# The last token group's rows reach the first two experts by products with a 0/1 matrix, and the last but one group is placed inside the loop

## The chip, the cores and the metric

The kernel runs on one core of one Trainium2 chip. The metric is the device time of one execution in microseconds, a median over runs. A core has TensorE (PE in the profile, with its weight loads as PEld), VectorE (DVE), ScalarE (ACT), GpSimd (POOL) and SyncE (SP, which here only issues DMAs). Each engine works through its own program in order, and the engines wait for each other on semaphores.

## The reference, cut to what matters

One block of attention, a layer norm, and a top-1 mixture of 32 experts on 8192 tokens of 256 values:

```python
Q = sign(x * sign(bv_q)); K = sign(x * sign(bv_k)); V = x * sign(bv_v)   # 4 batches of 2048 tokens
attn = where(causal, sigmoid(4 * (Q @ K.T) / 16), 0)
x1 = layernorm(x + attn @ V)
top1 = argmax(softmax(x1 @ w_router)); gate = its probability
pos = (how many earlier tokens chose the same expert); accepted = pos < 320
slot = where(accepted, top1 * 320 + pos, none)
buf[slot] = x1                                 # 32 experts x 320 rows
y = (silu(buf @ w_gate) * (buf @ w_up)) @ w_down
out = layernorm(x1 + where(accepted, gate * y[slot], 0))
```

## The kernel before, in words

The work has two phases. In the first, the 8192 tokens are taken in 16 groups of 512 (4 batches of 4 groups; a group is 4 tiles of 128 tokens). A batch is a loop of 40 steps; in each step TensorE makes a tile of scores, ScalarE takes its sigmoid twice (into a rounded "high" part and a full copy), VectorE subtracts the two to a "low" part (`low`, L1202), and TensorE adds the products with the values. Tables at the file's head say at which step k of a batch a group's other work is issued on each engine: for instance `PLACE` (VectorE turns counts into slots) and `GATE` (the gate value, in two parts). Group 14 is the third group of the last batch, group 15 the fourth; group 15's own work can only start when the loop is over.

A finished group is normalised (`rstd` on POOL, `normalise` on ScalarE and VectorE, into `xrow`), turned by TensorE, routed (`router`, `pick`, `counts`, `place`), and its 4 tiles of rows (256 values, the gate and the token's number) are scattered by POOL to `expert_rows` in HBM, at the rows in `slot`: `scatter` (L542), one indirect DMA per tile.

In the second phase each expert's 320 rows come back: SP loads 256 of them into `xs[e]` (`load_xs`) and the last 64 of two experts into one tile (`load_rest`), TensorE turns them into PSUM (`turn_x`), ScalarE copies them to the rounded `x_h`, VectorE makes the low part `x_l` (`low_x`), and TensorE multiplies with the split weights `w_h`, `w_l` (`gate_up`, `down`). ScalarE and VectorE prepare the weights (`high_weights`, `low_weights`). `turn(R, n)` is an expert's turn on each engine; for expert 0 TensorE's order is `gate_up(0,0)`, `turn_x(1)`, `gate_up(0,1)`. VectorE's `combine` multiplies by the gate and adds the token's row, and the rows are scattered to the output.

The two phases meet in this order. On POOL:

```python
rstd(last + 3, 1)            # group 15's root
scatter(last + 2, 0)         # group 14's rows
...
token_numbers(last + 3, 1)
scatter(last + 3, 1)         # group 15's rows
rows_alone(last + 3, 2 * B - 1, 1)
```

On SP all of these rows must have landed (`scattered`) before the first `load_xs`. TensorE, which has nothing to do meanwhile, runs products that nobody reads (`keep_warm`): 22 behind the loop, 6, and 49 behind the counts. VectorE places group 14 (L1374) and closes its gate (L1380) behind the loop, and splits the weights of experts 0 and 1 once all rows are scattered (L1392 to L1394). The rows that did not reach an expert are also written to the output (`store_alone`, 512 KB a group); ScalarE waits for the last such store (`alone_out`, L863) ahead of its `turn(0, 2)`, since it then overwrites the buffer.

## Time and profile before

| | |
|---|---|
| time, median of 3 runs | 536.95 us (536.78 to 537.89) |
| the profiled execution's own time | 540.78 us |
| its span | 539.1 us |
| PE busy | 516.2 us (96%) |
| DVE, ACT, POOL busy | 407.4, 378.9, 377.6 us |
| mean granted TensorE clock | 0.994 of full speed |

The span is what the profiler saw from the first to the last instruction; times of single instructions below are counted from the span's start. PE's busy time also holds the products that nobody reads.

### The profile page before, as it was taken

To read this page: it belongs to the slowest core of one execution; us is meant where nothing else is said; L and a number is where in the kernel's file an instruction comes from. 1 tells how busy PE (TensorE), PEld (TensorE's weight loads), DVE (VectorE), ACT (ScalarE), POOL (GpSimd) and SP (SyncE) were. 2 spreads that over 40 slices of the span, in tenths; PEclk is the share of its full clock that TensorE was granted. 3 is DMA by queue.
4 is the path that set the end of the run, shared out by engine and by line. 5 is a ranking of instruction groups with operands and counts; after the bars stand their busy time and mean duration, and the time that the engine had idled before them with its cause. 6 is when DMAs were issued, how large, how long until landed. Compare 5 with 4: busy or idle time off the path is not lost.

```text
span 539.1 us, 12188 instructions
## 1 busy us (share of the span) xinstructions
PE 516.2 (96%) x4021; PEld 457.1 (85%) x4021; DVE 407.4 (76%) x1031; ACT 378.9 (70%) x774; POOL 377.6 (70%) x497
## 2 busy tenths in 40 slices
PE   6999999999999999999999988999999999999992
PEld 5889898898888898988989747999988999999981
DVE  4884877876878948688766636888888888888873
ACT  5886968868878879688786513677767667777752
POOL 4647867776879688777775270577777777787776
PEclk9999999999999999999999999999999999999997
DMA  7995332263332433338741016477586666776211
GB/s 253 374 356 181 87 99 61 79 177 101 109 84 80 124 108 79 91 49 274 229 171 62 2 44 157 125 232 216 179 257 195 198 198 208 220 234 191 76 41 51
DMA packets 91919, 81.54 MB, mean 151 GB/s; under 512 B 31642, under 2 KB 83082, under 8 KB 91856
## 3 DMA queue, kind: packets, MB, share of 16 engines
q1 hardware_dynamic: 84320, 66.38, 41.7%
q0 software_dynamic: 6912, 14.30, 7.7%
q8 instruction: 33, 0.54, 0.4%
q14 instruction: 30, 0.25, 0.2%
q10 hardware_dynamic: 624, 0.07, 0.1%
HBM read 44.33 MB, written 37.90 MB: 153 GB/s over the span
## 4 chain that ended last, share of the span: by engine, by line
PE 86%; DVE 3%; issue 3%; POOL 3%; DMA 2%; ACT 1%; SPq 0%; ACTq 0%; DVEq 0%; POOLq 0%
PE ps L932 11%; PE ps L934 11%; PE ps L933 11%; PE ps L910 10%; PE ps L1096 8%; PE ps L1104 7%; PE ps L1097 7%; PE ps L1122 5%; PE ps L1130 3%; PE ps L1069 3%; PE ps L951 2%; PE ps L964 2%; PE ps L1119 1%; PE ps L1121 1%; PE ps L1120 1%
## 5 line engine op out<-in xcount | busy, mean ns | idle before, releaser
L932 PE MATMUL ps<-v_hl,hl_ring 128*128 128x256 f32 x544 | 178.2, 328 | 1.6 <-DVE xs L1209 1.4
L933 PE MATMUL ps<-v_hl,hl_ring 128*128 128x256 f32 x544 | 153.3, 282 | 0.0
L934 PE MATMUL ps<-v_hl,hl_ring 128*128 128x256 f32 x544 | 153.1, 281 | 0.0
L932 PEld LDWEIGHTS ps<-v_hl,hl_ring 128*128 128x128 f32 x544 | 103.3, 190 | 17.6 <-DVE xs L1209 2.1
L1202 DVE TENSOR_TENSOR hl_ring<-ps,hl_ring 128x512 fp32r<-128x512 f32 (+3 forms) x160 | 94.1, 602 | 21.3 <-ACT ps L705 14.9
L933 PEld LDWEIGHTS ps<-v_hl,hl_ring 128*128 128x128 f32 x544 | 103.4, 190 | 2.7
L703 ACT ACTIVATE hl_ring<-ps 128x512 fp32r<-128x512 f32 (+3 forms) x160 | 86.2, 539 | 24.3 <-PE ps L910 24.0
L934 PEld LDWEIGHTS ps<-v_hl,hl_ring 128*128 128x128 f32 x544 | 103.1, 190 | 0.0
L705 ACT ACTIVATE ps<-ps 128x512 f32<-128x512 f32 (+3 forms) x160 | 87.4, 547 | 0.0
L910 PE MATMUL ps<-q_t,k_t 128*128 128x512 bf16 (+3 forms) x320 | 85.0, 349 | 0.2 <-DVE hl_ring L1202 0.2
L542 POOL DMA_INDIRECT expert_rows<-xrow,slot x64 | 64.4, 1007 | 29.4 <-issue 23.2
L1096 PE MATMUL ps<-hl_ring,v_hl 128*128 128x320 f32 x256 | 80.8, 328 | 0.3 <-DVE hl_ring L1473 0.3
L1097 PE MATMUL ps<-hl_ring,v_hl 128*128 128x320 f32 x256 | 76.0, 309 | 0.0
L626 POOL DMA_INDIRECT out_dram<-alone,ids x55 | 61.5, 1118 | 19.5 <-issue 17.4
L826 ACT ACTIVATE a_buf<-ps 128x320 f32<-128x320 f32 x64 | 27.9, 437 | 43.1 <-PE ps L1104 24.2
L1096 PEld LDWEIGHTS ps<-hl_ring,v_hl 128*128 128x128 f32 x256 | 48.1, 188 | 7.0 <-issue 6.5
L1308 DVE TENSOR_TENSOR v_hl<-xall,v_hl 128x1280 fp32r<-128x1280 f32 x32 | 47.9, 1498 | 7.1 <-issue 7.1
L1097 PEld LDWEIGHTS ps<-hl_ring,v_hl 128*128 128x128 f32 x256 | 48.1, 188 | 0.4
L1104 PE MATMUL ps<-hl_ring,v_hl 128*128 128x320 f32 x256 | 47.9, 309 | 0.0
L495 POOL TENSOR_TENSOR v_hl<-z,v_hl 128x1024 fp32r<-128x1024 f32 x15 | 36.0, 2398 | 12.0 <-ACT v_hl L695 12.0
L741 ACT ACTIVATE v_hl<-xall 128x1280 fp32r<-128x1280 f32 x32 | 40.5, 1264 | 0.2 <-PE ps L934 0.2
L1104 PEld LDWEIGHTS ps<-hl_ring,v_hl 128*128 128x128 f32 x256 | 40.2, 188 | 0.0
(170 smaller groups left out, 1104.4 us busy)
## 6 DMA issues: line engine op xcount, KB each, us to landing
expert_rows<-xs SPq DMA_DIRECT2D x40, 258.0 KB, 5.8
xs<-expert_rows SPq DMA_DIRECT2D x32, 258.0 KB, 2.8
out_dram<-alone SPq DMA_DIRECT2D x16, 512.0 KB
xall<-in_L_ffn_w_gate_dram SPq DMA_DIRECT2D x32, 256.0 KB
xall<-in_L_ffn_w_up_dram SPq DMA_DIRECT2D x32, 256.0 KB
xall<-in_L_ffn_w_down_dram SPq DMA_DIRECT2D x32, 256.0 KB
xall<-in_L_attn_x_dram SPq DMA_DIRECT2D x15, 512.0 KB, 5.6
xs<-expert_rows SPq DMA_DIRECT2D x31, 64.5 KB, 3.4
```

The lines of the kernel that those rows point to most:

```text
L542: g_.indirect_dma_start(out=buf_rows, out_offset=bass.IndirectOffsetOnAxis(ap=slot[:, par, i:i + 1], axis=0), in_=xrow[:, par, i, :], in_o ...
L626: g_.indirect_dma_start(out=out_rows, out_offset=bass.IndirectOffsetOnAxis(ap=ids[:, e % NIDS, t:t + 1], axis=0), in_=o_s[e % 3][:, t, :], ...
L703: s_.activation(hl_ring[:, 0, k % WRING, lo:GQ], ps[:, k % SB, lo:GQ], ACT.Sigmoid, scale=0.25)\
L705: s_.activation(ps[:, k % SB, lo:GQ], ps[:, k % SB, lo:GQ], ACT.Sigmoid, scale=0.25)\
L910: last = mm(o, k_t[:, c, j * P:(j + 1) * P], q_t[:, g, c, lo:GQ], start=(c == 0 and not diag), stop=(c == DC - 1), skip_group_check=diag)
L932: mm(o, ah, v_hl[:, 0, j, :], start=(j == 0 and i % 2 == 0), stop=False, skip_group_check=True)
L933: mm(o, ah, v_hl[:, 1, j, :], start=False, stop=False, skip_group_check=True)
L934: last = mm(o, al, v_hl[:, 0, j, :], start=False, stop=(j == GT * g + i), skip_group_check=True)
L1096: mm(o, wh, xh[:, c, :], start=(c == 0), stop=False)
L1097: mm(o, wl, xh[:, c, :], start=False, stop=False)
L1104: last = mm(o, wh, xl[:, c, :], start=False, stop=(c == DC - 1))
L1202: v_.tensor_tensor(hl_ring[:, 1, r, lo:GQ], ps[:, k % SB, lo:GQ], hl_ring[:, 0, r, lo:GQ].bitcast(F32), ALU.subtract).then_inc(al_ready, 1)
```

## The change

Five things are done.

1. **Group 14 is placed in the loop.** VectorE's `place` moves from behind the loop to step 37 and its gate to steps 35 and 37. POOL scatters three of group 14's tiles, then computes the first half of group 15's root (as far as the normalised rows need it), scatters the fourth tile, and computes the second half.
2. **Weights earlier.** The splitting of expert 0's weights moves into the loop (ScalarE step 34, VectorE step 33); expert 1's high part stays at ScalarE's step 36 of the loop and its low part is made on POOL ahead of the scatters of group 14.
3. **The rows of groups 0 to 14** for experts 0 and 1 are loaded (`base_in`: 256 + 64 + 64 rows, then 256) when group 14 has landed and ahead of group 15's scatter, and are turned to PSUM by products with the identity that leave the sum open (`early_rows`, 10 tiles).
4. **The rows of group 15** are added to these sums: VectorE compares each of group 15's tokens' slots with the slots of expert 0's 384 and expert 1's 256 columns, which gives a matrix of ones and zeros (`hits`, 8 tiles), and TensorE multiplies the high and the low part of group 15's normalised rows (`last_h` by ScalarE, `last_l` by POOL) by it (`last_rows`, 16 + 16 products).
5. **The orders behind it.** POOL's scatter of group 15 waits for `base_in`. SP then loads `xs[2]`, `xs[0]`, the rests, `xs[1]`, `xs[3]` and puts the last `store_alone` behind all of them. Of the 49 unread products 2 stay. TensorE runs both halves of expert 0's `gate_up` and the first of expert 1's ahead of `down(0)` and `turn_x(2)`.

The core of the diff:

```diff
-SUM = {... 3: (40, 41)}
+SUM = {... 3: (40, 40)}
+PLACE_LAST = 37
+GATE_LAST = (35, 37)
...
# SP
-            for par in range(2):
-                sp.wait_ge(scattered[par], 16 * GT * B * NG // 2)
+            sp.wait_ge(scattered[0], 16 * GT * B * NG // 2)
+            sp.wait_ge(scattered[1], 16 * GT * (B * NG // 2 - 1))
+            for e in range(2):
+                if e == 1:
+                    sp.wait_ge(x1_ready, x1_by_act(last + NG - 1, GT))
+                    sp.wait_ge(x1_late, GT // 2)
+                sp.dma_start(xs[:, e, 0:CFULL, :], buf_rows[e * CAP:e * CAP + CFULL * P, :]
+                             .rearrange("(i p) w -> p i w", p=P)).then_inc(base_in[e], 16)
+                if e == 0:
+                    for h in range(2):
+                        sp.dma_start(xs[h * CREST:(h + 1) * CREST, 0, CFULL, :],
+                                     buf_rows[h * CAP + CFULL * P:(h + 1) * CAP, :]).then_inc(base_in[0], 16)
+            sp.wait_ge(scattered[1], 16 * GT * B * NG // 2)
+            load_xs(2)
+            sp.wait_ge(xs_turned, 2)
             load_xs(0)
...
# POOL
-            rstd(last + 3, 1)
-            scatter(last + 2, 0)
+            pool.wait_ge(gate_step, 3 * (last + 2) + 2)
+            pool.wait_ge(wh_ready, 2)
+            g_.tensor_tensor(w_l[:, 1, :, :], raw[:, 1, 0:WK, :], w_h[:, 1, :, :].bitcast(F32), ALU.subtract)                .then_inc(wl_ready, 1)
+            scatter(last + 2, 0, range(GT - 1))
+            first_root(last + 3)
+            scatter(last + 2, 0, range(GT - 1, GT))
+            second_root(last + 3)
             pool.wait_ge(x1_ready, x1_by_act(last + 3, GT))
             pool.wait_ge(x1_late, GT // 2)
+            pool.wait_ge(last_high, 1)
+            g_.tensor_tensor(last_l, xrow[:, 1, :, 0:D], last_h.bitcast(F32), ALU.subtract).then_inc(last_low, 1)
             token_numbers(last + 3, 1)
+            pool.wait_ge(base_in[0], 48)
+            pool.wait_ge(base_in[1], 16)
             scatter(last + 3, 1)
...
# PE
-            keep_warm(49)
+            keep_warm(2, bank=3)
...
+            def early_rows(e):
+                pe.wait_ge(base_in[e], 48 if e == 0 else 16)
+                for c in range(DC):
+                    for t in range(CT if e == 0 else CFULL):
+                        mm(turned_tile(e, t, c), xs[:, e, t, c * P:(c + 1) * P], ident[:, :],
+                           start=(t == 0 and (e == 0 or c == 0)), stop=False, skip_group_check=True)
+            def last_rows(e, hits):
+                for i in range(GT):
+                    pe.wait_ge(hit_ready, e * GT + i + 1)
+                    for rows in (last_h, last_l):
+                        for c in range(DC):
+                            o = ps[:, c, 0:W0] if e == 0 else ps[:, M1, c * W1:(c + 1) * W1]
+                            last = mm(o, rows[:, i, c * P:(c + 1) * P], hits[:, i, :], start=False,
...
# DVE, behind the loop
-            place(G - 1, 0)
...
-            gate(G - 1, 0, 1)
...
+            for hits, at, w in ((hits_0, 0, W0), (hits_1, W0, W1)):
+                for i in range(GT):
+                    v_.tensor_scalar(hits[:, i, :], slot_of[:, at:at + w], slot_f[:, i:i + 1], None, ALU.is_equal)\
+                        .then_inc(hit_ready, 1)
```

How this stands in the engines' programs, at three places. First TensorE, from the last count product (L982 before, L1047 after) to the first expert product (L1096, L1161). Before:

```order
L982 MATMUL ps<-hot,onesb 128x128
L886 MATMUL ps<-q_t,onesb 128x512 x49
L1069 MATMUL ps<-ident,xs 128x128 x4
L1074 MATMUL ps<-ident,xs 128x128 x2
L886 MATMUL ps<-q_t,onesb 128x512 x2
L1096 MATMUL ps<-hl_ring,v_hl 128x320
```

After:

```order
L1047 MATMUL ps<-hot,onesb 128x128
L951 MATMUL ps<-q_t,onesb 128x512 x2
L1217 MATMUL ps<-ident,xs 128x128 x10
L1227 MATMUL ps<-v_hl,hl_ring 128x384 x16
L1227 MATMUL ps<-v_hl,hl_ring 128x256 x16
L1161 MATMUL ps<-hl_ring,v_hl 128x320
```

The six transposes of expert 0 have become ten products that serve experts 0 and 1, and 32 products with the 0/1 matrix stand behind them.

Second POOL, from the end of the loop's work to the last scatter. `small` is the root's scratch, L542 (before) and L587 (after) the scatters. Before, groups 14 and 15:

```order
L507 TENSOR_SCALAR small<-mv 128x4
L508 TENSOR_TENSOR small<-mv,mone 128x4
L510 TENSOR_TENSOR small<-small,mhalf 128x4
L512 TENSOR_TENSOR small<-small 128x4
L513 TENSOR_TENSOR small<-mv,small 128x4
L515 TENSOR_TENSOR small<-small 128x4
L517 TENSOR_SCALAR small<-small 128x4
L519 TENSOR_TENSOR small<-small,mhalf 128x4
L542 DMA expert_rows<-xrow,slot 10240x258 x4
L532 COPY xrow<-tok 128x4
L534 TENSOR_SCALAR tok<-tok 128x4
L542 DMA expert_rows<-xrow,slot 10240x258 x4
```

After, as far as `last_l`; the two token-number rows and the four scatters of group 15 follow it:

```order
L683 TENSOR_TENSOR v_hl<-xall,v_hl 128x1280
L587 DMA expert_rows<-xrow,slot 10240x258 x3
L548 TENSOR_SCALAR small<-mv 128x4
L549 TENSOR_TENSOR small<-mv,mone 128x4
L551 TENSOR_TENSOR small<-small,mhalf 128x4
L553 TENSOR_TENSOR small<-small 128x4
L587 DMA expert_rows<-xrow,slot 10240x258
L558 TENSOR_TENSOR small<-mv,small 128x4
L560 TENSOR_TENSOR small<-small 128x4
L562 TENSOR_SCALAR small<-small 128x4
L564 TENSOR_TENSOR small<-small,mhalf 128x4
L691 TENSOR_TENSOR hl_ring<-xrow,hl_ring 128x1024
```

Three of group 14's four scatters now stand ahead of the root, and one in its middle.

Third SP's queue of DMAs, from the last rows scattered to the ids of the first experts (L398 before, L422 after). Before:

```order
L392 DMA xs<-expert_rows 128x2x258
L423 DMA xs<-expert_rows 64x258
L392 DMA xs<-expert_rows 128x2x258
L348 DMA out_dram<-alone 128x4x256
L392 DMA xs<-expert_rows 128x2x258
L410 DMA xs<-expert_rows 64x258 x2
L392 DMA xs<-expert_rows 128x2x258
L410 DMA xs<-expert_rows 64x258 x4
L398 DMA ids<-expert_rows 128x2x1 x2
```

After, with the four `base_in` loads (L451, L455) at its head:

```order
L451 DMA xs<-expert_rows 128x2x258
L455 DMA xs<-expert_rows 64x258 x2
L451 DMA xs<-expert_rows 128x2x258
L416 DMA xs<-expert_rows 128x2x258 x2
L434 DMA xs<-expert_rows 64x258 x2
L416 DMA xs<-expert_rows 128x2x258
L434 DMA xs<-expert_rows 64x258 x2
L416 DMA xs<-expert_rows 128x2x258
L434 DMA xs<-expert_rows 64x258 x4
L372 DMA out_dram<-alone 128x4x256
L422 DMA ids<-expert_rows 128x2x1 x2
```

The store (L348, L372) has moved from behind three loads to behind twelve.

## Rows read from the trace of the kernel before

**Rows 1.** Busy time by stretch: start:end, length, engines, granted clock, DMA share, GB/s.

```profile
303.20:315.20 12.00, 10.24 (x67) 4.72 (x66) 8.17 (x35) 3.76 (x7) 7.84 (x14) 1.00 0.06 19
346.00:520.00 174.00, 174.00 (x1200) 159.57 (x1199) 150.96 (x349) 123.21 (x238) 130.38 (x180) 1.00 0.65 195
532.00:534.00 2.00, 0.00 (x0) 0.00 (x0) 0.00 (x0) 0.40 (x1) 1.39 (x3) 0.61 0.18 66
```

**Rows 2.** Chain that ended last, pieces between 319 and 329: start, us, what.

```profile
322.34 0.37 SPq L392
...
322.75 3.74 DMA xs<-expert_rows
...
326.53 0.45 PE ps L1074 x2
...
327.70 0.39 PE ps L1096
...
328.38 0.15 PE ps L1097
```

**Rows 3.** Timeline of POOL: start, us, instruction, idle before and releaser.

```profile
305.72 0.22 POOL L507 TENSOR_SCALAR small<-mv 128x4 f32<-128x4 f32 x1 [11.54 <-DVE mv L1224]
...
307.31 0.20 POOL L512 TENSOR_TENSOR small<-small 128x4 f32<-128x4 f32 x1
...
316.06 1.07 POOL L542 DMA_INDIRECT expert_rows<-xrow,slot  x1 [0.91 <-issue]
...
319.99 0.97 POOL L542 DMA_INDIRECT expert_rows<-xrow,slot  x1 [0.30 <-issue]
```

**Rows 4.** Timeline of PE behind the counts.

```profile
313.85 10.74 PE L886 MATMUL ps<-q_t,onesb 128*128 128x512 bf16 x49
```

**Rows 5.** Timeline of DVE from the loop's end to the last slots.

```profile
302.35 0.69 DVE L1209 TENSOR_TENSOR xs<-ps,xall 128x512 f32<-128x512 f32 x1 [1.66 <-PE ps L934]
...
305.71 0.42 DVE L1257 TENSOR_REDUCE hot<-hot 128x32 bf16<-128x160 bf16 x1
...
315.03 0.16 DVE L1301 SCALAR_TENSOR_TENSOR slot<-rt,ps 128x4 uint32<-128x4 f32 x1
```

**Rows 6.** Single lines: ns min/median/max, first and last start, form.

```profile
L495 POOL TENSOR_TENSOR v_hl<-z,v_hl x15: 2375/2397/2434, 19.2 to 281.8; 128x1024 fp32r<-128x1024 f32 x15
...
L695 ACT ACTIVATE v_hl<-z x15: 1044/1055/1082, 18.1 to 275.4; 128x1024 fp32r<-128x1024 f32 x15
...
L1378 DVE TENSOR_SCALAR xrow<-xs,mv,small x2: 409/410/411, 307.3 to 307.6; 128x256 f32<-128x256 f32 x2
```

**Rows 7.** Timeline of ACT: expert 1's second silu.

```profile
337.70 0.44 ACT L826 ACTIVATE a_buf<-ps 128x320 f32<-128x320 f32 x1 [2.15 <-PE ps L1104]
```

**Rows 8.** Timeline of SP's DMA issues.

```profile
287.72 0.37 SPq L348 DMA_DIRECT2D out_dram<-alone  x1
...
327.56 2.40 SPq L410 DMA_DIRECT2D xs<-expert_rows  x4
...
334.63 1.12 SPq L404 DMA_DIRECT2D ids<-expert_rows  x2
```

**Rows 9.** Busy time by half microsecond behind the store issued at 287.72.

```profile
290.00:290.50 0.50, 0.50 (x16) 0.19 (x6) 0.19 (x1) 0.01 (x1) 0.34 (x1) 1.00 0.36 113
```

**Rows 10.** Timelines of DVE and PE: what the turn of expert 2 hands to `down`.

```profile
345.05 0.47 DVE L1414 TENSOR_TENSOR act_h<-a_buf,ps 128x320 f32<-128x320 f32 x1
...
346.59 0.36 PE L1119 MATMUL ps<-v_hl,act_r 128*128 128x256 f32 x1
```

**Rows 11.** Timelines of POOL and DVE where an indirect DMA meets a DVE instruction.

```profile
220.26 0.97 POOL L542 DMA_INDIRECT expert_rows<-xrow,slot  x1 [0.30 <-issue]
220.36 0.34 DVE L1191 TENSOR_SCALAR k_t<-q_t,qk_sgn 128x512 bf16<-128x512 bf16 x1
...
347.09 1.48 DVE L1308 TENSOR_TENSOR v_hl<-xall,v_hl 128x1280 fp32r<-128x1280 f32 x1
347.46 2.10 POOL L626 DMA_INDIRECT out_dram<-alone,ids  x1 [0.60 <-issue]
```

More of the change, by code:

```diff
@@ L430, in _ @@
             load_rest(3)
+            store_alone(last + NG - 1, (NG - 1) % 2)
             for e in range(U):
@@ L535, in token_numbers, with scatter @@
                 atleast(pool, tok_step, G * 2 + 2, settle=True)
-            def scatter(G, par):
+            def scatter(G, par, tiles=range(GT)):
                 atleast(pool, gate_ready, G + 1, settle=True)
                 atleast(pool, slot_ready, G + 1, settle=True)
-                for i in range(GT):
+                for i in tiles:
                     g_.indirect_dma_start(
@@ L850, in turn @@
                 silu(R, n, 0)
-                if ahead:
+                if ahead and R * U + n >= 1:
                     high_x(R, n + 1)
@@ L1334, in batch @@
                             row_statistics((b - 1) * NG + g, 0, g % 2)
+                    if last and k == NS - 7:
+                        low_weights(0, 0)
                     for g in (3, 0, 1, 2):
@@ L1342, in batch @@
                             pick(G, k - PICK[g])
-                        late = last and g == NG - 2
-                        if k == PLACE[g] and not late:
+                        early = last and g == NG - 2
+                        if k == (PLACE_LAST if early else PLACE[g]):
                             place(G, g % 2)
                         for part in range(2):
-                            if k == GATE[g][part] and not (late and part == 1):
+                            if k == (GATE_LAST if early else GATE[g])[part]:
                                 gate(G, g % 2, part)
@@ L1460, in turn @@
                     low_weights(R, n + 1)
-                if ahead:
+                if ahead and R * U + n >= 1:
                     low_x(R, n + 1)
```

88 lines of the change are left out of this document (63 added, 25 removed).

## The prediction

> **What bounds the kernel now.** I read the busy times by stretch first. From 346 to 520 us, with 28 of the 32 experts, TensorE is busy for all 174.00 us at full clock, while VectorE has 151 and ScalarE 123 [rows 1]. So a microsecond by which the experts start earlier is a microsecond off the end, as long as nothing else starves TensorE. The change edits the seam between the phases, and there TensorE's busy time misleads: from 313.85 it runs 49 products that nobody reads, 10.74 us of them [rows 4].
>
> So I read the chain that ended last, from 319 to 329. It goes over no unread product. It ends: POOL's last scatter of group 15 (issued 319.99 to 320.96 [rows 3]), SP's first load at 322.34, a load issued at 322.75 that needs 3.74 us, two transposes, and at 327.70 the first expert product [rows 2]. I call that last moment the start of the experts. Ahead of it POOL's timeline shows the real queue. The root of group 15 begins at 305.72, when VectorE's statistics are there (POOL had sat idle for 11.54 us until then), and the scatter of group 15 begins at 316.06 [rows 3], 0.87 us behind VectorE's slots, which are written at 315.03 to 315.19 [rows 5]. From the slots to the start of the experts pass 12.5 us: a scatter to HBM, a load back, a transpose. The change takes this round trip off the path for experts 0 and 1.
>
> **The change part by part.** The sum is made against the profiled execution, 540.78 us with a span of 539.1; that is 3.83 above the median of 536.95, and I carry the difference over to the median.
>
> *Placing group 14 in the loop.* This adds eight small VectorE instructions, the longest of them 0.42 us and the slot one 0.16 [rows 5], together at most 1.7 us, ahead of two subtractions of the loop. What hides them is that VectorE sits idle for 1.66 us at the loop's end, waiting for TensorE's products [rows 5]; without that cover they would cost up to 1.7. Price 0.
>
> *POOL.* It has 11.54 idle us ahead of the root. Into them go expert 1's low weights, 1280 columns at 2.40 us for 1024 [rows 6], so 3.0 us, and three scatters, each 0.97 with 0.30 between them [rows 3], behind a first issue of 0.91, so 4.5 us. They must end by 305.72, so group 14's slots are wanted by 301.2. VectorE's idle time begins at 300.69, so the slots lie between about 300 and, if all of it fell behind the subtractions, 302.4. I take no delay.
>
> *The fourth scatter and the early load.* Its predecessor, the root's first half, ends at 307.51 (the product at 307.31 plus 0.20). An indirect DMA took 0.91 to begin behind a semaphore and 1.07 to run, so 309.5. SP moved 1.38 after the end of the last scatter before (320.96 to 322.34), so the first of four early loads goes at 310.9. The next ones follow by 0.41 and 0.60 (2.40 for four [rows 8]), so the third goes at 311.9 and the fourth at 312.5. To land they need between 2.8 us (the store issued at 287.72 [rows 8] has moved its 512 KB by about 290.5; traffic is down to 113 GB/s in the half microsecond before [rows 9]) and the 3.74 of the load at 322.75, which had a store and other loads around it. I take 3.3: expert 0's rows are there at 315.2, expert 1's at 315.8.
>
> *TensorE from there.* Early products: the two transposes at 326.53 took 0.45, so 0.22 a tile; ten tiles cost 1.35 for expert 0 and 0.9 for expert 1, so they run from 315.2 to 317.4. No row here shows a full-precision product of this shape with the identity; between 0.1 and 0.45 a tile (one taking the time of the pair) it is 1.0 to 4.5 in all, and I keep the transpose's price. The 0/1 products: a 320-column product takes 0.15 [rows 2], so 0.18 for 384 and 0.12 for 256 columns: 16 x 0.18 + 16 x 0.12 = 4.8, to 322.2. The 0/1 matrix itself: VectorE starts it 0.15 behind the old slot time, at 315.3; a 256-column compare costs about 0.41 and a 384-column one at most 0.61 [rows 6]. Four of the latter and four of the former end by 319.4, and each is there before TensorE asks for it (the first at 317.4, one each 0.7, then one each 0.5). ScalarE's copy of group 15's rows (1024 columns, 1.06 [rows 6]) stands in front of the logits copy; even if all of it went onto the slots, they would come at 316.3, still ahead of 317.4. POOL's low part (2.40) ends near 314. Both are hidden by the early load, and without that cover would cost their 1.06 and nothing.
>
> *Start of the experts.* Before, 0.72 us went by between the last transpose's end (326.98) and the first product; those copies now lie beside expert 1's 16 products, which take 1.9. So the experts start at 322.2 in place of 327.70: **5.5 us earlier**.
>
> *What is late next.* POOL now holds the scatter of group 15 until the early loads have landed (315.8), so it begins at 316.7 and not 316.06, and SP is released at 323.0. Queued behind that wait are group 15's rows for every other expert. (a) Expert 2's load goes first and lands by 326.7; TensorE wants it three half-turns and a `down` behind 322.2, later than 329. (b) The 512 KB store goes behind twelve loads, which took 7.6 us before (322.34 to 329.96 [rows 8]): issued at 330.6, landed at 333.4. ScalarE waits for it behind expert 1's second silu, which ended at 338.14 [rows 7] and now ends at 332.6, so ScalarE stands for 0.8 us. Its delay reaches TensorE through VectorE's product for expert 2, which ends at 345.52 while `down` takes it at 346.59 [rows 10]: 1.07 us of slack hide it. (c) The reload of slot 0 for expert 4 stands behind all id loads, which ended at 335.75 [rows 8]; that is now about 336.9, and with 3.3 us it lands at 340.2. It is used just ahead of the old 346.59, now 341.1, so it is just in time. Price of (a) to (c): 0, with almost no room.
>
> *Sum:* 540.78 - 5.5 = 535.3 for a profiled execution, and **531.5** for the median.
>
> *A rule against the change.* While POOL's indirect DMA at 220.26 ran, a VectorE tensor-scalar at 220.36 took its normal 0.34, and the DMA its normal 0.97; but where a 1.48 us VectorE subtraction was already running at 347.09, the DMA issued at 347.46 took 2.10 [rows 11]. So a running VectorE instruction holds the DMA's start, not the reverse. [...]
>
> **The rivals.**
>
> 1. *The store comes late.* For it: it has moved from behind three loads to behind twelve. Against: the loads' bytes are mostly through when it is issued. If it needs 5.0 instead of 2.8, ScalarE stands 3.0 us, 1.9 of it past the slack: the gain is 3.6, 533.4 us. An id load that delays expert 4's rows by as much gives the same.
> 2. *Compares and scatters take turns.* If each compare that is left at 316.7 (six of eight) waits for a scatter of 0.97 and its gap of 0.30, four of them go by 321.8 and the last ends near 322.6; its products end at 323.1: the gain is 4.6, 532.4. If instead each scatter waits 0.6 for a compare, SP is released 2.4 later and the store then costs 2.1: the gain is 3.4.
> 3. *POOL late.* If group 14's slots come at 302.4, the root moves by 1.2 us, and with it all that follows: the gain is 4.3, 532.7. For it: the slots' latest moment lies behind 301.2; against: the step at which they are placed has two subtractions behind it.
> [...]
> 5. *It does nothing*, because expert 2 or 4 then waits for the same round trip: 536.9. Against: 7 us of experts 0 and 1 lie in front of the first of these waits.
>
> **How the numbers follow.** Chances: forecast 0.66, rivals 0.12, 0.10, 0.06, 0.04, 0.02. The forecast's own range is 530.0 to 532.9 (landing times of 2.8 or 3.74 are worth 0.5 either way, the early products 1.0 better or, at double price, some 1 to 2 worse). The range of 8 in 10 takes in rivals 1 to 3 and the bound of the early products, and reaches 1.9 below the forecast for an early landing together with cheap products: 529.6 to 534.0. About 0.2% (1.1 us) is what a measurement of this kernel can tell from no change. Forecast and rivals 1 to 3 are faster by more: 0.94; rival 5 the same, 0.02; rival 4 slower, 0.04.
>
> **What would show it in the profile after.** The first expert product near 322.2; the early loads issued from 310.9 and the ten early products ending near 317.4; 32 products of 0.18 and 0.12 us in one row behind them; clock 1.00 throughout; group 15's scatter beginning near 316.7 at 0.97 each; ScalarE standing for about 0.8 us for the store, and TensorE without a wait of over 0.3 us between 322 and 346. I am wrong if group 15's root begins later than 305.9 (rival 3), if a compare or a scatter takes over 0.7 or 1.3 us (rival 2), if `down` of expert 2 waits for VectorE (rival 1), or if the clock shows less than 1.00 between 314 and 325 (rival 4).

## The result, and the profile after

The changed kernel takes 542.45 us (median of 6 runs, 542.28 to 543.18) where the kernel before took 537.29 beside it: a ratio of 1.0100 (95% interval 1.0089 to 1.0111), so 5.2 us **slower**. The prediction was 531.5 us, about 5.5 below the 536.95 that it started from. The profiled execution took 542.28 us with a span of 540.6.

At the seam the parts that the sum names stand in one row, earlier than forecast. TensorE's timeline (start, us, engine, line, instruction, count, idle before):

```profile
312.51 2.39 PE L1217 MATMUL ps<-ident,xs 128*128 128x128 f32 x20
314.66 4.93 PE L1227 MATMUL ps<-v_hl,hl_ring 128*128 128x384 f32 x32
319.43 0.31 PE L1161 MATMUL ps<-hl_ring,v_hl 128*128 128x320 f32 x1
```

The first expert product starts at 319.43, against 327.70 [rows 2]. From there to the span's end, though, the kernel before needed 211.4 us and this one needs 221.2. So the loss is not at the seam but in the experts, at full clock. Busy time from 346 to 520 us, in the columns of [rows 1], where the kernel before had TensorE busy for all 174.00:

```profile
346.00:520.00 174.00, 168.98 (x1143) 152.10 (x1142) 144.81 (x332) 114.86 (x226) 134.99 (x172) 1.00 0.62 183
```

The waits from 346 to 530 (what waited for what: us in total, times, longest):

```profile
ACT alone L908 <- POOL zrs L662: 37.0, 19, 3.1
...
DVE act_h L1513 <- ACT a_buf L890: 22.4, 14, 2.5
...
PE ps L1184 <- issue: 7.0, 14, 1.9
```

ScalarE stands for POOL's norm, VectorE for ScalarE's silu, and TensorE's `down` (L1184) for VectorE: the last row names no releaser, and the rows of the ring below show it by their times. It is not a single delay. The starts of ScalarE's weight copy (L803 here) serve to time the loop, and from 349.68 on every pair of experts takes 13.04 us (one takes 14.01; no run explains that one). Here 349.68 to 362.74 is one pair, and 349.68 to 507.12 is twelve:

```profile
349.68 1.27 ACT L803 ACTIVATE v_hl<-xall 128x1280 fp32r<-128x1280 f32 x1
...
362.74 1.27 ACT L803 ACTIVATE v_hl<-xall 128x1280 fp32r<-128x1280 f32 x1
...
507.12 1.26 ACT L803 ACTIVATE v_hl<-xall 128x1280 fp32r<-128x1280 f32 x1
```

In the kernel before a pair takes 12.50 in each of 14 pairs, and TensorE is full. There 344.79 to 357.29 is one pair, and 344.79 to 494.79 is twelve:

```profile
344.79 1.26 ACT L741 ACTIVATE v_hl<-xall 128x1280 fp32r<-128x1280 f32 x1
...
357.29 1.26 ACT L741 ACTIVATE v_hl<-xall 128x1280 fp32r<-128x1280 f32 x1
...
494.79 1.26 ACT L741 ACTIVATE v_hl<-xall 128x1280 fp32r<-128x1280 f32 x1
```

These two steady paces are called the fast rhythm (12.50 us a pair) and the slow rhythm (13.04) from here on.

One period of the slow rhythm shows a ring of waits:

```profile
407.19 1.59 ACT L908 ACTIVATE o_third<-z,zrs 128x256 f32<-128x256 f32 x3 [2.08 <-POOL zrs L662]
...
408.69 0.41 ACT L890 ACTIVATE a_buf<-ps 128x320 f32<-128x320 f32 x1
...
409.13 0.49 DVE L1513 TENSOR_TENSOR act_h<-a_buf,ps 128x320 f32<-128x320 f32 x1 [1.48 <-ACT a_buf L890]
...
409.71 0.36 PE L1184 MATMUL ps<-v_hl,act_r 128*128 128x256 f32 x1 [0.30 <-issue]
...
410.19 0.30 DVE L1554 BATCH_NORM_AGGREGATE zmv<-zst 128x2 f32<-128x6 f32 x2
...
410.61 0.49 DVE L1510 TENSOR_TENSOR ps<-a_buf,ps 128x320 f32<-128x320 f32 x1
...
411.01 1.48 DVE L1403 TENSOR_TENSOR v_hl<-xall,v_hl 128x1280 fp32r<-128x1280 f32 x1
411.06 2.03 POOL L659 TENSOR_TENSOR zrs<-zrs,mhalf 128x2 f32<-128x2 f32 x1
...
413.39 1.09 ACT L908 ACTIVATE alone<-z,zrs 128x256 f32<-128x256 f32 x2 [1.76 <-POOL zrs L662]
...
414.53 0.44 ACT L890 ACTIVATE a_buf<-ps 128x320 f32<-128x320 f32 x1
...
415.72 0.47 DVE L1513 TENSOR_TENSOR act_h<-a_buf,ps 128x320 f32<-128x320 f32 x1
...
417.17 1.54 DVE L1403 TENSOR_TENSOR v_hl<-xall,v_hl 128x1280 fp32r<-128x1280 f32 x1
...
417.60 1.19 POOL L656 TENSOR_SCALAR zrs<-zmv 128x3 f32<-128x3 f32 x1
...
420.23 1.59 ACT L908 ACTIVATE alone<-z,zrs 128x256 f32<-128x256 f32 x3 [2.08 <-POOL zrs L662]
```

ScalarE's norm of three tiles (L908) has stood 2.08 us for POOL. The second silu (L890) is queued behind that norm in ScalarE's turn, VectorE's second product (L1513) has waited 1.48 us for the silu, and `down` starts 0.09 us behind the end of that product. VectorE is late now, so its next first product for the hidden tile (L1510) follows its statistics at once, and the subtract on the weights (L1403) starts 0.05 us ahead of POOL's power (L659). The power takes 2.03 us in 14 of the 16 turns with two tiles; the first of them, at 331.88, took 0.72, and in the kernel before all 16 take 0.73. That makes POOL's norm late, and ScalarE stands 1.76 us for it. In the other turn of the pair POOL's first step (L656) falls behind the subtract in the same way (417.60 against 417.17) and takes 1.19 us, where it takes 0.23 with no subtract running (338.79 in e7_shift), and at 420.23, 13.04 us behind the first row, ScalarE has stood 2.08 us again.

Where it starts is in POOL's timeline, at its first output scatter:

```profile
331.88 0.72 POOL L659 TENSOR_TENSOR zrs<-zrs,mhalf 128x2 f32<-128x2 f32 x1
332.68 0.20 POOL L662 TENSOR_TENSOR zrs<-zrs 128x2 f32<-128x2 f32 x1
338.15 1.11 POOL L675 DMA_INDIRECT out_dram<-alone,ids  x1 [5.27 <-issue]
339.28 1.28 POOL L656 TENSOR_SCALAR zrs<-zmv 128x3 f32<-128x3 f32 x1
...
340.80 0.88 POOL L659 TENSOR_TENSOR zrs<-zrs,mhalf 128x3 f32<-128x3 f32 x1
```

and in ScalarE's:

```profile
331.46 1.27 ACT L803 ACTIVATE v_hl<-xall 128x1280 fp32r<-128x1280 f32 x1 [2.13 <-DMA out_dram<-alone]
...
334.01 1.09 ACT L908 ACTIVATE alone<-z,zrs 128x256 f32<-128x256 f32 x2
...
342.00 1.59 ACT L908 ACTIVATE alone<-z,zrs 128x256 f32<-128x256 f32 x3 [2.39 <-POOL zrs L662]
```

The scatter stores the row that ScalarE's norm begins at 334.01, and starts 4.14 us behind that beginning; in the kernel before this is 1.54:

```profile
341.91 1.09 ACT L844 ACTIVATE alone<-z,zrs 128x256 f32<-128x256 f32 x2 [0.95 <-POOL zrs L613]
...
343.45 1.11 POOL L626 DMA_INDIRECT out_dram<-alone,ids  x1 [1.57 <-ACT alone L844]
```

"Issue" says only that no releaser is seen. The next norm is queued behind the scatter, and ScalarE stands 2.39 us for it. ScalarE had also stood 2.13 us for the store, the wait of which rival 1 warns. So there are two candidates for the kick, the delay that starts the slow rhythm: the store and the scatter. A third is the new order of the first turns.

### The profile page after: what moved, and what is told of

It reads as the page before. It is cut to its first block, busy times and chain, and to the rows that moved or that the text cites. A ratio compares the mean times of both kernels' runs of the same rounds, so it can differ in the third digit from the quotient of the medians.

```text
span 540.6 us, 12158 instructions
## 1 busy us (share of the span) xinstructions
PE 512.8 (95%) x3977; PEld 460.2 (85%) x4014; DVE 408.5 (76%) x1039; ACT 377.5 (70%) x775; POOL 394.0 (73%) x502
## 4 chain that ended last, share of the span: by engine, by line
PE 88%; issue 4%; DVE 3%; DMA 2%; POOL 1%; ACT 1%; SPq 0%; DVEq 0%; POOLq 0%; ACTq 0%
PE ps L997 11%; PE ps L998 11%; PE ps L999 11%; PE ps L975 10%; PE ps L1161 8%; PE ps L1169 7%; PE ps L1162 7%; PE ps L1187 5%; PE ps L1195 3%; PE ps L1134 2%; PE ps L1184 2%; PE ps L1016 2%; PE ps L1029 1%; PE ps L1186 1%; PE ps L1185 1%
## 5 line engine op out<-in xcount | busy, mean ns | idle before, releaser
L587 POOL DMA_INDIRECT expert_rows<-xrow,slot x64 | 65.2, 1019 | 31.2 <-issue 20.4
L975 PE MATMUL ps<-q_t,k_t 128*128 128x512 bf16 (+3 forms) x286 | 77.4, 345 | 3.6 <-issue 1.3
L1161 PE MATMUL ps<-hl_ring,v_hl 128*128 128x320 f32 x256 | 80.7, 327 | 0.0
L675 POOL DMA_INDIRECT out_dram<-alone,ids x55 | 56.0, 1018 | 28.3 <-issue 28.0
L908 ACT ACTIVATE alone<-z,zrs 128x256 f32<-128x256 f32 x54 | 29.0, 593 | 40.7 <-POOL zrs L662 39.3
L1161 PEld LDWEIGHTS ps<-hl_ring,v_hl 128*128 128x128 f32 x256 | 48.1, 188 | 6.3 <-issue 5.8
L1162 PEld LDWEIGHTS ps<-hl_ring,v_hl 128*128 128x128 f32 x256 | 48.1, 188 | 0.4
L1403 DVE TENSOR_TENSOR v_hl<-xall,v_hl 128x1280 fp32r<-128x1280 f32 x31 | 46.7, 1505 | 1.0 <-ACT v_hl L803 1.0
L659 POOL TENSOR_TENSOR zrs<-zrs,mhalf 128x2 f32<-128x2 f32 (+1 forms) x31 | 43.1, 1391 | 2.4
L803 ACT ACTIVATE v_hl<-xall 128x1280 fp32r<-128x1280 f32 x32 | 40.4, 1263 | 3.6 <-DMA out_dram<-alone 2.1
```

The lines of the kernel that those rows point to most:

```text
L587: g_.indirect_dma_start(out=buf_rows, out_offset=bass.IndirectOffsetOnAxis(ap=slot[:, par, i:i + 1], axis=0), in_=xrow[:, par, i, :], in_o ...
L675: g_.indirect_dma_start(out=out_rows, out_offset=bass.IndirectOffsetOnAxis(ap=ids[:, e % NIDS, t:t + 1], axis=0), in_=o_s[e % 3][:, t, :], ...
L975: last = mm(o, k_t[:, c, j * P:(j + 1) * P], q_t[:, g, c, lo:GQ], start=(c == 0 and not diag), stop=(c == DC - 1), skip_group_check=diag)
L1161: mm(o, wh, xh[:, c, :], start=(c == 0), stop=False)
L1162: mm(o, wl, xh[:, c, :], start=False, stop=False)
```

## Experiments

The theories: **T1**, two rhythms of one loop, each keeping itself up; a delay at the start selects one. **T2**, SP's transfers are late all along. **T3**, another cause of the kick than the store. **T4**, a delay is simply taken up by the next turns. **T5**, which came out of the first four runs: POOL's next piece of program is loaded only at its first output scatter. The pair times below are differences of the weight copy's starts; the scatter's lag counts from the start of ScalarE's first norm to the start of POOL's first output scatter. (The expectations count it from the end of the first row, 0.55 us later: their 1.0 is 1.54 here.) Each ratio is to the kernel before, run beside.

**e1_swap**, the changed kernel with ScalarE's order exchanged:

```diff
-                if n >= 2:
-                    second_norm(R, n - 2)
                 silu(R, n, 1)
+                if n >= 2:
+                    second_norm(R, n - 2)
```

> The changed kernel, with one exchange in ScalarE's turn of an expert: the second silu now stands ahead of the second norm of two experts before, in every turn. Theory T1: the expert loop has a second, slower rhythm that keeps itself going: VectorE late, its subtract on the weights begins just before GpSimd's power, the power takes about 2 us, the norm's scale is late, the second silu stands behind the norm in ScalarE's order and is late, and so VectorE is late again. The exchange cuts that ring at ScalarE, so a pair of experts should take 12.50 us again and not 13.04, VectorE's second product of a hidden tile should not stand for the second silu, and the time should be near the kernel before less the shorter seam, 537.3 - 6.7 = 530.6 us (529 to 533). Theory T2: the loss is steady because the loop's transfers run late on SyncE's queue; then the exchange changes nothing that matters, a pair still takes 13.04 us and the time stays at 541 to 543 us. Theory T4: a one-time delay at the loop's start and no rhythm; then too 541 to 543 us.

538.37 us, ratio 1.0019 (1.0006 to 1.0031). A pair takes 12.71, and ScalarE's wait for POOL's norm is gone from the longest waits, so the 13.04 goes through ScalarE's order, against T2. But it isn't 12.50, and the time is far from the 529 to 533 of T1. **e6_swap_before** makes the same exchange in the kernel before:

> The kernel before, with the exchange of the first experiment (the second silu ahead of the second norm in ScalarE's turn). If the exchange is neutral in the fast rhythm, a pair takes 12.50 us as in the kernel before and the time is 536.8 to 538 us. If the exchange makes a rhythm of its own, a pair takes 12.7 us as it did in the changed kernel with the exchange, and the time rises by some 3 us.

541.64 us in one run, about 12.71 a pair from the third on: the exchange has a rhythm of its own, and is no cure.

**e2_store** issues the store early:

```diff
             load_xs(1)
+            store_alone(last + NG - 1, (NG - 1) % 2)
             load_rest(0)
...
-            store_alone(last + NG - 1, (NG - 1) % 2)
             for e in range(U):
```

> The changed kernel, with the store of the last group's own rows issued behind the second expert's reload and ahead of the rest rows of the first pair, where it stood last of these loads. Theory T1 with the store as the kick: ScalarE no longer stands 2.1 us for the store at its third turn, the slow rhythm is not started, a pair takes 12.50 us and the time is 529 to 533 us. Theory T3: another thing starts the slow rhythm (the late row numbers that GpSimd's first output scatter waits for, or the first turns' new order on TensorE); then a pair still takes 13.04 us and the time stays at 541 to 543 us, though ScalarE does not stand. Theory T4 (a one-time delay by the store alone, nothing kept up): the time falls by no more than the 2.1 us, to 540 to 541 us.

542.43 us, 1.0093 (1.0080 to 1.0105), 13.04 a pair. ScalarE no longer stands for the store (its copy starts at 329.76), and the time is that of the changed kernel (542.45). The scatter's lag is still 4.01. So the store isn't the kick, and T4 falls here too: 2.1 us less delay of ScalarE bought nothing.

**e3_ids** loads the row numbers of two experts early:

```diff
             load_xs(3)
+            load_ids(0)
+            load_ids(1)
             load_rest(2)
```

> The changed kernel, with the row numbers of the first two experts loaded ahead of the rest rows of the second and third pair, and not behind the store. The store stays last and is later by these loads. Theory T1 with the store as the kick: the slow rhythm still starts, 13.04 us for a pair, 541 to 543 us. Theory T3 in the form that the late row numbers are the kick (GpSimd's first output scatter begins late and its later norm steps with it): a pair takes 12.50 us and the time is 529 to 533 us.

One run of 536.27 and five of 544.30 to 545.90, at the same granted clock (0.988 to 0.992). One program thus has two times, 8 to 10 us apart, which fits T1; that the short one is the fast rhythm is not shown, since only a long one was profiled (13.04 a pair). There ScalarE stood 5.15 us for the store, which is later in this order. The first expert's numbers were asked for by 327.6, no transfer of numbers there took more than 3.9 us, and the scatter at 341.04 still lagged by 3.80: it doesn't wait for them.

**e5_stand** holds ScalarE up once in the kernel before:

```diff
+            for i in range(3):
+                s_.activation(x1_t[:, :, :], x1_t[:, :, :], ACT.Copy).then_inc(stood, 1)
+                act.wait_ge(stood, i + 1)
             for R in range((E - 4) // U):
```

> The kernel before, with ScalarE held up once: three copies of a 128x1024 tile onto itself, about 3.2 us in all, at the place where it waits for the stores ahead of its third expert turn; nothing else is changed, and all transfers stand as in the kernel before. Theory T1: the one delay starts the slow rhythm, which lasts to the end: a pair of experts takes 13.04 us and no longer 12.50, and the time rises by 8 to 12 us, to 545 to 549 us. Theory T4: a delay is taken up in the next turns; the time rises by no more than 3.2 us, to at most 540.5 us. Theory T2 (transfers late in the queue): they are not, so as T4.

539.09 us, 1.0036 (1.0023 to 1.0049); one pair of 14.18, then 12.50. T1's 545 to 549 did not come: this delay of ScalarE, 3.23 us of copies, does not kick the loop, and T4 holds for it.

**e7_shift**: twelve GpSimd memsets of 128x1, in its idle time, which only move its program.

```diff
             rows_alone(last + 3, 2 * B - 1, 1)
+            for i in range(12):
+                g_.memset(stood[:, i:i + 1], 0.0)
```

> The changed kernel, with twelve GpSimd memsets of 128x1 added behind the last group's own rows, where GpSimd then stands idle for 10 us. They cost nothing there and move all of GpSimd's later instructions back by twelve places in its program. Theory T5: in the changed kernel GpSimd's first output scatter starts 3.2 to 3.6 us behind the row it stores (1.0 us in the kernel before) because GpSimd's next piece of program is loaded only there; this makes the next norm late and so starts the slow rhythm of 13.04 us. Then here the load falls into the idle time, the first output scatter starts about 1.0 us behind ScalarE's first norm, a pair takes 12.50 us, and the time is 529 to 533 us. Rival T3: the order of the first turns is what starts the rhythm; then the first scatter may come earlier, but a pair still takes 13.04 us and the time stays at 541 to 543 us.

533.74 us, 0.9937 (0.9923 to 0.9950): 0.7 above the range expected, but 8.7 us less than the changed kernel, for 0.44 us of memsets. Its POOL timeline:

```profile
321.38 0.44 POOL L700 MEMSET stood<- 128x1 f32 x12
...
335.95 1.11 POOL L676 DMA_INDIRECT out_dram<-alone,ids  x1 [2.64 <-ACT alone L911]
338.79 0.23 POOL L657 TENSOR_SCALAR zrs<-zmv 128x3 f32<-128x3 f32 x1 [1.73 <-DVE zmv L1557]
...
345.18 0.73 POOL L660 TENSOR_TENSOR zrs<-zrs,mhalf 128x2 f32<-128x2 f32 x1
```

The scatter's lag is 1.55, its wait has a releaser (ScalarE's row), and now POOL waits 1.73 us for VectorE. The order of the first turns is unchanged, so T3 in that form is out. The weight copies, in e7_shift's ScalarE timeline, are one pair and twelve pairs apart, 12.49 and 149.98 in place of 13.06 and 157.44:

```profile
349.86 1.26 ACT L806 ACTIVATE v_hl<-xall 128x1280 fp32r<-128x1280 f32 x1
...
362.35 1.26 ACT L806 ACTIVATE v_hl<-xall 128x1280 fp32r<-128x1280 f32 x1
...
499.84 1.26 ACT L806 ACTIVATE v_hl<-xall 128x1280 fp32r<-128x1280 f32 x1
```

ScalarE still stood 2.11 us for the store, so that is not what decides. The view of the transfers shows what moved. In the changed kernel one packet of the instruction queue q14 lies between 335 and 337.5 us (packets, MB, share), while the scatter is due:

```profile
q14 instruction: 1, 0.01, 0.8%
```

In e7_shift there is none of q14 from 317 to 337.5. Read by half microseconds, the last packet of q14 ahead of POOL's first output scatter, the start of that scatter, the time from the packet to it, and its lag (us):

| run | packet of q14 between | scatter starts | packet ahead of it by | lag |
|---|---|---|---|---|
| changed kernel | 336.0 and 336.5 | 338.15 | 1.65 to 2.15 | 4.14 |
| e1_swap | 338.0 and 338.5 | 340.01 | 1.51 to 2.01 | 3.75 |
| e2_store | 336.5 and 337.0 | 338.59 | 1.59 to 2.09 | 4.01 |
| e3_ids | 339.0 and 339.5 | 341.04 | 1.54 to 2.04 | 3.80 |
| e8_low | 336.0 and 336.5 | 338.31 | 1.81 to 2.31 | 4.05 |
| e14_128 | 336.0 and 336.5 | 338.17 | 1.67 to 2.17 | 4.06 |
| e16_pow_first | 335.5 and 336.0 | 337.73 | 1.73 to 2.23 | 4.01 |
| e7_shift | 316.5 and 317.0 | 335.95 | 18.95 to 19.45 | 1.55 |
| e10_shift_store | 317.0 and 317.5 | 335.98 | 18.48 to 18.98 | 1.55 |
| e11_shift_stand | 316.5 and 317.0 | 338.10 | 21.10 to 21.60 | 4.16 |
| e15_start12 | 315.5 and 316.0 | 335.97 | 19.97 to 20.47 | 1.54 |

The last four have the twelve memsets; in e11_shift_stand the lag is made by added work (below).

**e14_128** and **e15_start12** test whether it is the place in the program: 128 memsets instead of twelve, and the twelve at the start of POOL's program, 300 us earlier. That 128 instructions are a whole piece of program was an assumption of the author's.

> The changed kernel with 128 memsets of 128x1 on GpSimd in place of twelve, at the same place. [...] Theory T5 (the place of the first output scatter in its piece of program decides): a shift by a whole piece puts the scatter back at the start of a piece, it starts again 3.2 to 3.6 us behind its row, a pair takes 13.04 us and the time is 541 to 543 us. Rival: any work of GpSimd in that idle time helps (it keeps the engine or its queue going); then the scatter is in time and the time is 533 to 535 us as with twelve.

> The changed kernel with the twelve memsets of 128x1 at the start of GpSimd's program, 300 us ahead of the seam, and none behind the last group's rows. Theory T5 (the place in the program): the first output scatter starts about 1.0 us behind its row, a pair takes 12.50 us and the time is 533 to 535 us, as with twelve at the seam. Rival (what GpSimd does in the idle time ahead of its first norm decides): nothing is changed there, so 541 to 543 us.

542.57 us (1.0097, 1.0082 to 1.0113), lag 4.06, 13.04 a pair; and 533.58 us (0.9935, 0.9920 to 0.9950), lag 1.54, 12.50 a pair. The first output scatter of e14_128, then that of e15_start12:

```profile
338.17 1.11 POOL L676 DMA_INDIRECT out_dram<-alone,ids  x1 [5.20 <-issue]
...
335.97 1.11 POOL L678 DMA_INDIRECT out_dram<-alone,ids  x1 [2.88 <-ACT alone L911]
```

T5 was right on both. In e14_128 the memsets kept POOL busy for 3.72 us from 321.08 on and the lag was 4.06; in e15_start12 nothing was added there and it was 1.54. So POOL's being active ahead of the norm is out as a cause. In e14_128 a packet of q14 is back between 336.0 and 336.5, beside one between 317.0 and 317.5. In the seven runs of the table without the twelve memsets at either place the lag was 3.75 to 4.14 us, 2.2 to 2.6 more than the 1.54 of the kernel before. The 30 packets of q14 carry 0.25 MB in the changed kernel, about 8.2 KB each; how many instructions that is, no run shows. A shift by 128 brings the packet and the lateness back, which fits a piece of 128; a shorter piece that divides 128 is not excluded by these runs.

**e11_shift_stand**: e7_shift with the delay put back as work.

```diff
+            pool.wait_ge(os_ready, 1)
+            for i, part in enumerate((x1_t[:, :, :], x1_t[:, :, :], x1_t[:, 0, :])):
+                g_.memset(part, 0.0).then_inc(held, 1)
+                pool.wait_ge(held, i + 1)
             for R in range((E - 4) // U):
```

> The changed kernel with the twelve small memsets, and with GpSimd held up once, by three memsets of 2.6 us in all, between ScalarE's first norm and GpSimd's first output scatter: about the delay that the late piece of program gave, made by work. Theory T5 (it is the delay at this place that starts the slow rhythm, whatever makes it): the second norm is late by about 2.6 us, a pair takes 13.04 us and the time goes back to 540 to 543 us. Rival: the place of GpSimd's instructions in its program acts in another way all through the loop (each piece loaded at a bad place); then the stand costs at most its 2.6 us and a pair stays at 12.50 us: 533.7 to 536.5 us.

542.49 us, 1.0102 (1.0087 to 1.0117), lag 4.16, 13.04 a pair, with the same 14.01 in the same pair as in the changed kernel. So in this kernel it is the delay at this scatter, whatever makes it.

**e9_poolstand** and **e13_longstand** hold POOL up at the same place in the kernel before, by five memsets (2.57 us in the trace) and by six larger ones (6.01). The edit of the second:

```diff
+            pool.wait_ge(os_ready, 1)
+            for i, part in enumerate([x1_t[:, :, :]] * 6):
+                g_.memset(part, 0.0).then_inc(held, 1)
+                pool.wait_ge(held, i + 1)
             for R in range((E - 4) // U):
```

> The kernel before, with GpSimd held up once: five memsets, about 2.8 us in all, between the first norm's end and GpSimd's first output scatter. Nothing else is changed. Theory T1 with GpSimd as the kick: the one delay starts the slow rhythm, which lasts to the end: a pair takes 13.04 us and not 12.50, and the time rises by 7 to 10 us, to 544 to 548 us. Rival T4 (a delay is taken up by the next turns): a pair takes 12.50 us and the time rises by at most 2.8 us, to 537 to 540.5 us.

> The kernel before, with GpSimd held up once by six memsets, about 6.5 us in all, ahead of its first output scatter; 2.8 us at this place changed nothing (537.24 us, 12.50 us for a pair), and the second norm was late by less than 1 us. Theory T1 (two rhythms, and a large enough delay of GpSimd's norm takes the loop from one to the other in either kernel): a pair takes 13.04 us from there on and the time is 543 to 548 us. Rival (the slow rhythm needs something that only the changed kernel has): the delay is taken up within some pairs, 12.50 us again, and the time is 537 to 542 us.

537.24 us (1.0001, 0.9992 to 1.0010) with 12.50 a pair; and 548.70, 548.70, 548.97 and 541.61 us (1.0174, 1.0122 to 1.0227), with 13.04 a pair, the 2.03 us powers and the 14.01 too in the profiled one, which took 548.70. T1 had expected 544 to 548 of the first and 543 to 548 of the second. So both kernels have the slow rhythm, and a large enough delay of POOL selects it in either. T4 held for the small delay: the kernel before took a lag of 3.44 us without harm, and fell into the slow rhythm at 7.62. The changed kernel, with the orders on ScalarE, VectorE and POOL as they are, kept the fast one at 1.54 and 1.55 and fell in every trace with a lag from 3.80 (e3_ids) to 4.16. Where between them the limit lies was not measured. The run of 541.61 has no trace; by it this program, too, has two times.

**e10_shift_store**: e7_shift with the store early as in e2_store.

> The changed kernel with the twelve small memsets on GpSimd (which gave 533.74 us) and with the store of the last group's rows issued behind the second expert's reload. With the memsets alone ScalarE still stood 2.11 us for that store at 331.86, and the first two pairs took 12.65 and 13.31 us, 0.96 us more than two of 12.50. If the store is what that costs, the time is 532.3 to 533.2 us, with 12.50 us for each pair. Rival: GpSimd's first power, which follows VectorE's norms at once when nothing stands, meets the subtract on the weights (it took 1.86 us so when the store alone was moved), and this is enough to start the slow rhythm again: 540 to 543 us.

532.76 us, 0.9925 (0.9912 to 0.9938): the lowest median here, ahead of both kernels. Every pair takes 12.50 but the first (12.66). The store therefore costs about 1 us in the fast rhythm (1.0 by the medians, whose intervals overlap; 0.8 in the first two pairs of the profiles), and nothing that can be seen in the slow one. POOL's first power did take 1.86 us, without harm.

**e12_norm_first**: the changed kernel, POOL's norm ahead of its output scatters.

```diff
-                if n >= 3:
-                    store(R, n - 3, range(1))
                 if n >= 2:
                     second_rstd(R, n - 2)
                 if n >= 3:
-                    store(R, n - 3, tiles_of(n - 3)[1:])
+                    store(R, n - 3, tiles_of(n - 3))
```

> The changed kernel, without the memsets, with GpSimd's norm of an expert ahead of all output scatters of the expert before, where the first scatter stood ahead of it, in every turn. Theory T1: the late first scatter can then hold up no norm, the slow rhythm is not started, or does not keep itself up, and a pair takes 12.50 us: 532 to 535 us. Rival: scatters that wait behind a norm make GpSimd late by another way, since the norm waits for VectorE with nothing done meanwhile; a pair takes 12.7 to 13.1 us and the time is 537 to 543 us.

Twelve runs: eight of 532.37 to 535.59 us (0.9942, 0.9930 to 0.9953), four of 541.80 to 542.91, all at a clock of 0.990 to 0.995. The profiled one is of the eight, with 12.50 a pair. The order helps, but four runs still came out 8 us longer, as long as the slow rhythm makes them. They have no trace, so what started it there, with no scatter ahead of the norm, is open.

**e8_low** moves VectorE's subtract on the weights behind two others, and **e16_pow_first** lets it wait for POOL's power:

```diff
                 dve.wait_ge(wh_ready, e + 1)
+                if e >= 3:
+                    dve.wait_ge(zr_step, 3 * (e - 3) + 3)
```

> The changed kernel, with one exchange in VectorE's turn of an expert: the 128x1280 subtract on the weights stands behind the two subtracts on the turned rows and on the hidden tile, and no longer right behind the first product of a hidden tile. [...] Rival: the ring has another origin (late scatters alone); then a pair still takes about 13.04 us and the time stays at 541 to 543 us.

> The changed kernel, with one wait added on VectorE: the subtract on the weights of an expert waits until GpSimd's power for the expert three before has ended. GpSimd's late first scatter stays as it is. [...]

e8_low: 542.11 us (1.0103, 1.0088 to 1.0117). T1's side was powers of 0.73 to 0.89, 12.50 a pair and 529 to 533 us. All powers in the loop do take 0.73 or 0.89, but a pair takes 13.05: the time and the pair that the rival had forecast. It is not the same ring, though. ScalarE's wait for the norm into `alone` has fallen from 37.0 us to 1.5, and TensorE's products stand for the moved subtract instead (13 waits, 3.8 us from 346 to 530). So that run decides nothing about the ring. e16_pow_first: 537.32 us (1.0006, 0.9997 to 1.0016). By T1, with the 2.03 us power as a needed part of the ring, it was to be 12.50 a pair and 533 to 536 us; by the rival, the order of the queues alone as what keeps the slow rhythm up, 0.73 for the power, 12.7 or more a pair and above 537 us. The powers take 0.73 or 0.89, the 13.04 is gone and ScalarE's wait for the norm into `alone` falls from 37.0 to 7.1 us, though POOL's first scatter is as late as ever (4.01); but VectorE now waits 22.8 us for the power in all, and a pair takes 12.68. Without the long power the 13.04 is gone, then, but the added wait makes a rhythm of its own, and the time is the rival's (above 537 us) and not T1's. Neither side of that expectation was met whole.

## Why the prediction was wrong

The seam was foreseen in the main: the round trip is off the path, and the rows of the prediction come in its order. Its gain was about 1 us too high, and the loop behind it was wrong. Point by point:

- *Placing group 14, price 0; POOL's idle time.* POOL's part was right: its product for expert 1's weights takes 2.95 (3.0 forecast), and the three early scatters are out ahead of the root of group 15, which starts at 304.17. The price of 0 is not borne out. The 305.72 of [rows 3] belongs to an execution that was late there: four traces that equal the kernel before up to this point (e5_stand, e6_swap_before, e9_poolstand, e13_longstand) start the root at 302.71 to 303.51, and the twelve of the changed kernel and its variants at 303.68 to 304.39 (rows of e5_stand and of the changed kernel below). So the loop ends about 1 us later. Expert 0's weights, whose splitting moved into the loop too (1.49 us of VectorE at 289.67), got no price at all; which of the two moves costs it is open.

```profile
302.89 0.21 POOL L508 TENSOR_SCALAR small<-mv 128x4 f32<-128x4 f32 x1 [11.53 <-DVE mv L1228]
...
304.17 0.22 POOL L548 TENSOR_SCALAR small<-mv 128x4 f32<-128x4 f32 x1 [0.90 <-DVE mv L1317]
```

- *Early load.* SP's first goes at 309.00 (310.9 forecast), and expert 0's rows are in use at 312.51 (315.2). Of that 1.55 is the earlier root, and the landing took 2.4 to 2.7 us where 3.3 was taken.
- *Early products.* Ten tiles, 20 records in the trace, in 2.39 us; from the first to the first 0/1 product pass 2.15, where 2.25 was taken. The 0/1 products take 4.8 (4.8). Rival 2 did not happen: the eight compares take 2.46 in one row and are in time, and the scatters of group 15 take 1.23, then 0.97 to 0.98. Nor did the slower case, rival 4 with its chance of 0.04, a fall of TensorE's clock at the seam: the granted clock is 1.00 from 314 to 325. What such a fall would have cost, no run shows.
- *Start of the experts 5.5 us earlier.* By the two profiles 8.27, but the profiled execution of the kernel before was late there. The same four traces show the first product at 323.82 to 324.85, and the twelve at 319.24 to 319.95: about 4.5 us earlier, with 3.9 and 5.6 as the ends.
- *The store, slack 1.07 us, price 0.* ScalarE stood 2.13 us where 0.8 was forecast: the store landed 2.0 us earlier than forecast, but ScalarE was ready for it 3.3 earlier. Mis-sized: the price is about 1 us (e10_shift_store against e7_shift). Rival 1 gave 1.9.
- *Expert 2's and expert 4's rows.* In time.

The step that failed is the first one: "a microsecond by which the experts start earlier is a microsecond off the end, as long as nothing else starves TensorE". It took the full TensorE of the loop as a property of the loop, and every delay at its start as something paid once. The loop had a second rhythm, 0.54 us a pair slower, and the list *What is late next* followed SP's queue for who is late, not POOL's. The condition given for being wrong, `down` of expert 2 waiting for VectorE, was seen (0.60 us at 338.77), and the store is its cause, as rival 1 had it: with the store early that wait is gone (e2_store, e10_shift_store), with it late it stands in the fast rhythm too (0.59 us in e7_shift). But it is not the loss: in e2_store the time stayed.

The sum can now be closed. From the first product to the end the changed kernel needs 221.2 us and e7_shift 211.7 (531.6 less 319.85), as the kernel before (211.4). The 9.4 us are 7.46 in the twelve pairs shown, the rest ahead of them and behind. Had the fast rhythm stayed, the forecast would have been 1.3 to 2.2 us too low: 532.8 us with the store moved, 533.7 without. That is about what the smaller gain at the seam and the store's price leave.

Shown: the late scatter of POOL as the kick in the changed kernel, its place in the program as the reason for the scatter's lateness, and two rhythms of the loop in either kernel. Argued only: that the long power behind the subtract is needed for the slow one. Open: what starts the slow rhythm in the long runs of e12_norm_first, and where the limit of the lag lies. That the instruction packet in the window is POOL's own is inferred from its moving with POOL's memsets.

## What to carry to other kernels

A loop in which one engine is full can have a second steady rhythm in which it isn't (13.04 us a pair here, beside 12.50), if several engines wait for each other in a ring: look for the place where one instruction just gets ahead of another, and ask of a delay at the loop's start whether it can change that order, since then it is paid in every turn. A change can lose at a place it does not touch, by moving where an instruction stands in its engine's program: twelve memsets more on POOL took the first output scatter's lag from 4.14 to 1.55 us, the packet of q14 from 336.0 to 316.5, and 8.7 us off the time (e7_shift); when the period of an unchanged loop differs, shift the program by a few small instructions, as e7_shift did, before blaming the edit. Keep a time-critical instruction (here a norm) from being queued behind one that can be late: that brought eight of twelve runs to the fast time (e12_norm_first). And take the start of a sum from several executions: the one profiled here was about 3 us late at the seam.

## What was not expected of the hardware

- The place of GpSimd's first output scatter in its program cost 2.2 to 2.6 us there (a lag of 3.75 to 4.14 in place of 1.54); twelve instructions more ahead of it took it away (1.55 in e7_shift, 1.54 in e15_start12), 128 in place of the twelve brought it back (4.06 in e14_128).
- Where a VectorE subtract had a lead of 0.05 us (411.01 against 411.06), a power of POOL took 2.03 us in place of 0.73, as the second pair of [rows 11] has it for a DMA. With POOL 0.23 us ahead, in e7_shift, the power takes 0.73 and the subtract its normal 1.48, and it is POOL's next instruction that takes 0.97 in place of 0.20 and ends 0.07 behind the subtract:

```profile
345.18 0.73 POOL L660 TENSOR_TENSOR zrs<-zrs,mhalf 128x2 f32<-128x2 f32 x1
345.41 1.48 DVE L1406 TENSOR_TENSOR v_hl<-xall,v_hl 128x1280 fp32r<-128x1280 f32 x1
345.99 0.97 POOL L663 TENSOR_TENSOR zrs<-zrs 128x2 f32<-128x2 f32 x1
```

The subtract takes 1.48 in either order; what takes longer is the POOL instruction that starts behind it (2.03 there, 0.97 here).

- A full-precision product of 128 columns with the identity shows as two records in the trace, 20 of them in 2.39 us, and the eight compares took 2.46 us in all where 4.1 was estimated.
